# Four passes of a loop over attention batches, written out instead of looped on the engines

**Trace summary.** How to read it: one execution, slowest core, us unless ns; L and a number is a source line. 1 busy time by engine, 2 the same in 40 slices (tenths; PEclk the granted TensorE clock), 3 DMA queues, 4 the chain that set the end, 5 groups by cost and what they waited for, 6 DMA issues and landing times. The chain is left out here.

```text
span 1397.0 us, 27271 instructions
## 1 busy us (share of the span) xinstructions
PE 1309.3 (94%) x8312; PEld 776.9 (56%) x8312; DVE 1078.8 (77%) x2227; ACT 925.5 (66%) x1776; POOL 456.2 (33%) x487
## 2 busy tenths in 40 slices
PE   3999999999999999999999999999968999999995
PEld 2534454444444444444544445443546799999984
DVE  5889789888978887897898888889577745555566
ACT  3387767777777776776677677778655645565555
POOL 3334203301511330151133020111146636666662
PEclk8699999999999999999999999999999999999998
DMA  5554434334424433442443444242056447777694
GB/s 166 135 167 129 125 126 141 104 119 142 134 68 135 145 95 115 143 140 79 129 138 94 138 124 132 78 135 73 17 184 207 170 142 134 135 156 146 136 185 132
DMA packets 110089, 181.47 MB, mean 130 GB/s; under 512 B 20368, under 2 KB 67600, under 8 KB 105872
## 3 DMA queue, kind: packets, MB, share of 16 engines
q1 hardware_dynamic: 90576, 155.70, 36.6%
q0 software_dynamic: 18816, 23.60, 9.7%
q10 hardware_dynamic: 576, 0.79, 0.3%
HBM read 99.67 MB, written 79.30 MB: 128 GB/s over the span
## 5 line engine op out<-in xcount | busy, mean ns | idle before, releaser
L802 ACT ACTIVATE prob<-ps_sc 128x512 f32<-128x512 f32 x1024 | 551.3, 601 | 195.0 <-PE ps_sc L1064 194.1
L847 DVE TENSOR_REDUCE nm<-ps_ring 128x1 f32<-128x512 f32 x1024 | 638.5, 679 | 53.0 <-PE ps_ring L1049 52.5
L1049 PE MATMUL ps_ring<-qk 48*128 48x512 f32 x1024 | 408.6, 471 | 11.9 <-DMA qk<-hbm_self 7.1
L1064 PE MATMUL ps_sc<-qk 50*128 50x512 f32 x1024 | 389.8, 454 | 10.7 <-ACT prob L802 9.6
L1064 PEld LDWEIGHTS ps_sc<-qk 50*128 50x128 f32 x1024 | 161.5, 187 | 301.5 <-ACT prob L802 215.7
L1081 PE MATMUL ps_out<-prob,va 128*32 128x512 f32 x2048 | 276.8, 613 | 1.6 <-ACT ot L678 0.7
L1902 PE MATMUL ps_gu<-x2f,we 128*128 128x256 f32 (+1 forms) x1320 | 214.9, 317 | 3.2 <-ACT sg L1524 2.3
L1902 PEld LDWEIGHTS ps_gu<-x2f,we 128*128 128x128 f32 x1320 | 183.8, 191 | 17.1 <-ACT sg L1524 3.2
L1049 PEld LDWEIGHTS ps_ring<-qk 48*128 48x128 f32 x1024 | 167.1, 189 | 43.2 <-DVE nm L847 27.2
L1902 PE MATMUL ps_dn<-we,hf 128*128 128x256 f32 x864 | 115.6, 285 | 7.1 <-DVE hf L1766 7.1
L607 POOL TENSOR_TENSOR rstd<-mv,eps 128x2 f32<-128x2 f32 x32 | 6.3, 197 | 345.9 <-DVE mv L935 345.9
(11 more groups left out here) (182 smaller groups left out, 1578.6 us busy)
## 6 DMA issues: line engine op xcount, KB each, us to landing
qk<-hbm_cross SPq DMA_DIRECT2D x384, 64.0 KB, 2.3
qk<-hbm_self SPq DMA_DIRECT2D x372, 64.0 KB, 2.3
hbm_self<-stage SPq DMA_DIRECT2D x16, 1024.0 KB, 3.9
hbm_cross<-stage SPq DMA_DIRECT2D x16, 1024.0 KB, 4.1
slots_x<-zeros SPq DMA_DIRECT2D x8, 1360.0 KB, 5.9
xs<-slots_x SPq DMA_DIRECT2D x40, 272.0 KB, 3.2
weraw<-w_moe SPq DMA_DIRECT2D x11, 768.0 KB, 4.7
xin<-x SPq DMA_DIRECT2D x9, 512.0 KB, 4.0
```

The lines of the kernel that those rows point to most:

```text
L802: nc.scalar.activation(prob[:, s % 2, j, :], ps_sc[:, score_bank(h.cur, HG * s + j), :], ACT.Exp, scale=HD ** -0.5).then_inc(exp_done[a], 1)
L847: nc.vector.tensor_reduce(nm[:, g % 2, r:r + 1], bank(slot), axis=AX.X, op=ALU.max, negate=True).then_inc(max_done[a], 1)
L1049: nc.tensor.matmul(bank(slot), qk[rows, 0, pair, P * c:P * c + P], qk[rows, 1, pair, :], start=True, stop=True).then_inc(smax_done[a], 1)
L1064: nc.tensor.matmul(ps_sc[:, score_bank(inst, n), :], qk[rows, 1, h // 2, P * c:P * c + P], qk[rows, 0, h // 2, :], start=True, stop=True). ...
```

**Starting point.**

| | us |
|---|---|
| median of 3 runs | 1394.81 |
| the profiled execution | 1398.77 |
| its span, first to last instruction | 1397.0 |
| TensorE matmuls busy | 1309.3 (94%) |
| VectorE busy | 1078.8 (77%) |
| ScalarE busy | 925.5 (66%) |
| GpSimd busy | 456.2 (33%) |

**Computes.**

```python
x = _layernorm(x + _L0_attn_ref(x, L0_attn_Wqkv, L0_attn_Wout), axis=-1)
x = _layernorm(x + _L0_xattn_ref(x, ctx_1024, ctx_1024, ...), axis=-1)
x = _layernorm(x + _L0_ffn_ref(x, L0_ffn_gate_w, ...), axis=-1)
...
attn = jnp.einsum('bhtd,bhsd->bhts', q, k) * scale
attn = jax.nn.softmax(attn, axis=-1)
out = jnp.einsum('bhts,bhsd->bhtd', attn, v)
```

**Modification.** The four passes of the loop become eight halves in each engine's program, with k a Python integer.

```diff
             for h in before_loop():
                 half(h)
-            with eng.Fori(3, B - 1) as k:
+            for k in range(3, B - 1):
                 half(first(k, second(k - 1)))
                 half(second(k, first(k)))
             for h in behind_loop():
                 half(h)
```

**After the run.** About level: a run takes 0.35% less time than it did.

| | before | after |
|---|---|---|
| median | 1394.99 us (12 runs, 1392.49 to 1397.15) | 1390.06 us (12 runs, 1387.15 to 1394.17) |
| ratio | | 0.9965, 95% interval 0.9953 to 0.9976 |
| profiled execution, its span | 1398.77, 1397.0 us | 1388.14, 1386.4 us |
| instructions executed | 27271 | 25088 |

The account below looks back on a forecast made before the run. The prediction took a chain of score product, exponential and maximum on TensorE, ScalarE and VectorE, TensorE busiest, as the bound. 1394.8 - 11.0 (three jumps) - 1.5 (pace of written-out halves) = 1382.3 us; range 1377 to 1389 us.

Parts of the forecast that it names:

- the jump back was on the path: Loop's back edge at the end of three of four passes: all engines meet the gap, so it is on the path.
- each engine fetches anew and all of them meet the gap: At the seam ScalarE stands 2.37 us, then TensorE 0.81 us; each engine seems to fetch instructions anew, the chain passing it on.
- The step that failed: Price of one jump back: 121.87 us a pass with a jump against 118.2 us without, so 3.67 us.
- the 11.0 us of this term: Three jumps back in the loop, 3 x 3.67 us, claimed to be gone once the loop is written out.
- The smaller term: Pace of written-out halves, 117.5 us for two against 118.2 us in the loop's last pass; estimated gain 1.5 us.
- SyncE's added waits: SyncE gains a few waits for transfers that ended long before; no time was counted for them.
- The rival: Eight written-out halves each lose 2 us fetching on ScalarE or TensorE: 16 us lost, kernel 1400 us; chance of slower 0.04.

**Why the prediction was right in its direction and wrong in its size.**

The forecast was 1382 us, a gain of 12.8 us; measured were 1390.06 us, a gain of 4.9 us (12 runs of each, ratio 0.9965, interval 0.9953 to 0.9976).

**The main cause.** Before, ScalarE and VectorE ran out of instructions at each jump back to the loop's head: at the first one 2.8 and 3.5 us pass between the branch and the next instruction. The chain of scores, exponentials and maxima hands about 1.45 us of this on at each of three jumps. With the loop, its jumps and its register arithmetic kept, and only an instruction added that announces the jump early, those gaps shrank to 0.3 us and the kernel took 1390.23 us, ratio 0.9965 (0.9953 to 0.9977), which is all of the measured gain within the interval. The Trainium skill, "Runtime: NRT & Kernel Launch", section "Instruction fetch mechanics", says that a taken branch to instructions that are not loaded forces a fetch by DMA before work goes on. The trace agrees for these two engines: two 8 KB instruction packets start 0.9 and 1.4 us behind their branches, and both go on 1.9 and 2.1 us after. When the jump is announced, no instruction packet at all stands between 380 and 760 us, where the loop before had 30 of 8 KB. Why the later packets of a pass vanish with those at the jump, no run shows.

**The account.** A pass is a self and a cross half, and TensorE's granted clock fell to half in some of them; with those falls taken off, the four passes of the looped kernel (a second trace of it) last 120.10, 120.17, 120.08 and 118.69 us, together 479.0 us; the second is 121.69 less the 1.52 us that its one fall cost. The fourth ends without a jump. With the jump announced the four last 474.7 us, written out 474.1 us (118.46, 118.48, 118.43 and 118.77, the third being 119.93 less 1.50 for a fall). So 4.4 us are the fetches behind three jumps, and 0.5 us are the register arithmetic and whatever else leaves with it: 4.9 us, as timed. The 4.4 us rest on an experiment; the 0.5 us are a remainder of single traces, and the timed runs (1390.23 and 1390.06 us) don't tell it from nothing.

**Point by point.**
- That the jump back was on the path, and that engines fetch instructions anew there: right, and now shown.
- That each engine fetches anew and all of them meet the gap: right for two of five. In the trace of before GpSimd, SyncE and TensorE started their next instruction 0.2 to 0.3 us behind their branches, and no instruction packet started there. Only ScalarE and VectorE stood still. With only ScalarE looped a pass with a jump is 1.2, 1.2 and 0.9 us longer; with all engines but ScalarE looped about 1.0 us; with all looped 1.4 us.
- The step that failed: the jump was priced at 3.67 us, the mean of three passes between SyncE's loads (121.87 us) less one pass without a jump (118.2 us), with the remark that the difference was not work. It was not work, but it was not the jump alone either. In the second trace of the looped kernel a pass between two of these loads with a jump and at full clock takes 120.06 us (298.62 to 418.68), and with the jump announced (657.4 - 301.4) / 3 = 118.67 us. So of the 11.0 us of this term 3 x 1.39 = 4.2 us are jumps (4.4 by the account above). Then 3 x (121.87 - 120.06) = 5.4 us are TensorE's granted clock, which in that one execution fell to 1.2 GHz for 6.8, 3.4 and 3.4 us. And 3 x (118.67 - 118.2) = 1.4 us are the pass used as the measure, which was itself short. The second trace had one fall there instead of three, and the mean clock over the runs is equal with and without the loop (0.9775).
- The sign of it stood beside the price, in the windows cut over the same passes: the clock beside the three passes with a jump was 0.97, 0.99 and 0.99, that beside the pass without one 1.00. The mean hid the rest: from load to load the three take 123.1, 121.7 and 120.8 us in that trace. A price for three equal jumps has to be about three times the same.
- The smaller term, 1.5 us for the pace of written-out halves, was estimated from early halves that carry less work: 0.5 us by the account above.
- That SyncE's added waits cost nothing: nothing in the traces speaks against it, and no run tried it by itself.
- The rival, a long straight program that loses 2 us of fetching in each of eight halves: not seen. ScalarE, VectorE and TensorE's matmuls have no gap without a releaser of more than 0.2 us between 280 and 780 us in the trace of the written-out kernel.

**What to carry to other kernels.**

A loop on the engines can cost something at its back edge, on some engines and not on others: look for a gap that ended without anything waited for ("issue") on the first instruction of the body, at the sequencer's rows of the loop's line, and for instruction packets right behind the branch, before writing the loop out. Announcing the jump gives the same time as writing all out (1390.23 and 1390.06 us) with the small program kept. And price an event from several single occurrences, each by itself, in stretches whose granted clock is 1.00, never from a mean over passes or from the difference of two spans: here one profile lay 4 us above the median of its own kernel, which is most of the effect.

**What the runs showed of the hardware.**

- A jump back over a body of two halves costs ScalarE 2.8 to 3.0 us and VectorE 3.1 to 3.5 us between branch and next instruction (three jumps of one trace); GpSimd, SyncE and TensorE go on within 0.2 to 0.3 us. The two that stop have 391 and 383 instructions a pass in the trace; GpSimd has 58, SyncE about 190, TensorE over 1600. So the length of the body alone doesn't decide it, and no run varied it. Where VectorE jumps without ScalarE the gap is 3.1 us (405.7 to 408.8).
- With the jump announced ScalarE and VectorE run their bodies three more times without one instruction packet; without it each pass fetches ten of 8 KB.
- TensorE's granted clock falls from 2.4 to 1.2 GHz for 3.4 or 6.8 us now and then while the engine is busy (6.50 of the 7.10 us ahead of one fall). How many falls there are changes between executions, but their place is not free: of eleven in the attention of six traces, seven began 53.1 to 53.6 us behind the first exponential of a self half (343.1, 466.0 and 827.8 us in the trace of before). Why there, no run shows. Each 3.4 us at 1.2 GHz cost 1.1 to 1.5 us. The runs of one kernel lie 5 to 8 us apart, and those with a lower mean clock tend to be the longer ones (written out: 1387.15 us at 0.980, 1393.69 us at 0.974).
- Writing code out moved one small thing that stays unexplained: the 16 exponentials of the last pass from 676 to 692 us take 15.90 us instead of 15.58 in the written-out kernel (15.88 with the loop on ScalarE alone; 15.65 in the looped kernel in every pass).
